# Depthwise filter vectors stored four times, and each band read from four copies

### What is the reference?

```python
def ref(x, ...):
    rep = silu(bn(conv(x, w3, 1), g1, b1, m1, v1) + bn(conv(x, w1, 0), g2, b2, m2, v2))
    y = rep + conv(x, dw7, 3, groups=256) + conv(x, dwk, 3, groups=256)
    return silu(bn(y, g3, b3, m3, v3))

out = x + ref(group_norm(x), ...)
```

### What does the change do?

The vectors get four places in memory in place of one. The first is written as before, and chunk 0 reads it alone. Then three more stores of the vectors and of their tail are issued. From chunk 1 on, partitions 0 to 29 of a band read the first copy, 30 to 59 the second, and so on, each at the same offset in its copy as before. SyncE waits ahead of the bands of chunk 1 until the copies are stored, and ScalarE waits for the same ahead of its first write of sums, as the memory that it writes held the vectors.

```diff
+COPIES = 4
@@
-    vec_d = nc.dram_tensor("band_vectors", [C // 2 + 1, BAND * 4], F16, kind="Internal").ap()
+    vec_d = nc.dram_tensor("band_vectors", [COPIES, C // 2 + 1, BAND * 4], F16, kind="Internal").ap()
@@ def load_band(n, s):
-            half = CC * BAND
+            half, part = CC * BAND, BLOCK // COPIES
             for h in range(2):
-                v = vec_d[bass.ds(n * (CC // 2) + h * (CC // 4), CC // 4)]
-                src = bass.AP(v.tensor, v.offset, [[1, BLOCK], [1, half]])
+                v = vec_d[0, bass.ds(n * (CC // 2) + h * (CC // 4), CC // 4)]
+
+                copy = (C // 2 + 1) * BAND * 4 if n else 0
+                if n == 1:
+                    sp.wait_ge(s_vec, 48 + (COPIES - 1) * 32)
+                src = bass.AP(v.tensor, v.offset, [[copy + part, COPIES], [1, part], [1, half]])
                 dst = S[s][0:BLOCK].rearrange("p c k z m -> p (c k z m)")[:, h * half:(h + 1) * half]
                 sp.dma_start(dst, src).then_inc(s_loaded[s], 16)
@@
+        def store_vectors(r):
+            sp.dma_start(vec_d[r, 0:C // 2], vech.rearrange("p k z m -> p (k z m)")).then_inc(s_vec, 16)
+            sp.dma_start(vec_d[r, C // 2:C // 2 + 1, 0:P], tail[:]).then_inc(s_vec, 16)
@@
-        sp.dma_start(vec_d[0:C // 2], vech.rearrange("p k z m -> p (k z m)")).then_inc(s_vec, 16)
-        sp.dma_start(vec_d[C // 2:C // 2 + 1, 0:P], tail[:]).then_inc(s_vec, 16)
+        store_vectors(0)
         sp.dma_start(sc_d, dscale[:]).then_inc(s_vec, 16)
         load_x(2, 2)
         sp.wait_ge(s_vec, 48)
         load_band(0, 0)
         load_scales()
+        for r in range(1, COPIES):
+            store_vectors(r)
         load_x(3, 3)
@@ def scalar
-        act.wait_ge(s_vec, 48)
+        act.wait_ge(s_vec, 48 + (COPIES - 1) * 32)
```

### What does the profiler show before the change?

How to read it: one execution, slowest core, us unless ns; L and a number is a source line. 1 busy time by engine, 2 the same in 40 slices (tenths; PEclk the granted TensorE clock), 3 DMA queues, 4 the chain that set the end, 5 groups by cost and what they waited for, 6 DMA issues and landing times.

```text
span 1661.9 us, 31393 instructions
## 1 busy us (share of the span) xinstructions
PE 1613.5 (97%) x13233; PEld 1125.9 (68%) x13233; DVE 1507.9 (91%) x2006; ACT 958.7 (58%) x1151; POOL 182.3 (11%) x186
## 2 busy tenths in 40 slices
PE   4999999999998999999999999999999999999997
PEld 4999899999984555555555555555555555555554
DVE  7888788899999999999999999999999999999984
ACT  3677677777775555555455455455455455555543
POOL 2433333335330000000000000000000000000000
PEclk9999999999999999999999999999999999999999
DMA  9899999999884554554554454455454455454443
GB/s 242 281 313 317 268 270 291 282 300 297 225 250 150 191 213 166 186 186 157 176 211 182 175 197 158 169 204 196 162 206 162 156 202 210 157 195 177 157 148 124
DMA packets 130448, 345.06 MB, mean 208 GB/s; under 512 B 22762, under 2 KB 89218, under 8 KB 130306
## 3 DMA queue, kind: packets, MB, share of 16 engines
q1 hardware_dynamic: 130306, 343.04, 62.2%
HBM read 239.97 MB, written 103.04 MB: 206 GB/s over the span
## 4 chain that ended last, share of the span: by engine, by line
PE 89%; DVE 5%; DMA 2%; issue 2%; ACT 2%; POOL 0%; DVEq 0%; POOLq 0%
PE banks L1283 67%; PE banks L574 13%; PE banks L552 9%; DMA depthwise_out<-high 2%; DVE high L825 1%; ACT high L664 1%; DVE low L976 0%; PE banks L534 0%; PE banks L529 0%; DVE bn L780 0%; ACT high L673 0%; DVE high L1482 0%; ACT high L1347 0%; DVE high L1441 0%; DVE high L1518 0%
## 5 line engine op out<-in xcount | busy, mean ns | idle before, releaser
L1283 PE MATMUL banks<-high,low 128*128 128x392 f16 x6912 | 1149.4, 328 | 8.1 <-DVE high L1482 5.1
L1283 PEld LDWEIGHTS banks<-high,low 128*128 128x128 f16 x6912 | 669.1, 97 | 488.1 <-issue 6.1
L1347 ACT ACTIVATE high<-high,bias,scale 128x784 f32<-128x784 f32 (+2 forms) x132 | 138.0, 1094 | 390.4 <-DVE high L1528 384.1
L574 PE MATMUL banks<-high 120*128 120x168 f16 (+3 forms) x4608 | 305.4, 219 | 6.1 <-issue 3.1
L574 PEld LDWEIGHTS banks<-high 120*128 120x128 f16 (+1 forms) x4608 | 299.3, 97 | 10.1 <-issue 3.6
L825 DVE TENSOR_TENSOR high<-banks,high 120x1024 f16<-120x1024 f32 x192 | 234.1, 1220 | 32.2 <-ACT high L664 31.5
L664 ACT CAST high<-banks 120x1024 f16<-120x1024 f32 x192 | 194.1, 1011 | 99.2 <-PE banks L552 99.0
L552 PE MATMUL banks<-turn,mid 128*120 128x128 f32 (+1 forms) x1536 | 208.3, 279 | 9.9 <-DVE high L825 6.2
L1307 ACT CAST high<-high 128x1680 f16<-128x1680 f32 x124 | 154.0, 1242 | 96.6 <-DVE high L1469 81.6
L1482 DVE TENSOR_TENSOR high<-high 128x1680 f16<-128x1680 f32 x124 | 181.5, 1463 | 0.0
L552 PEld LDWEIGHTS banks<-turn,mid 128*120 128x120 f32 (+1 forms) x1536 | 164.8, 136 | 12.2 <-DVE high L825 7.7
(11 more groups left out here) (124 smaller groups left out, 834.8 us busy)
## 6 DMA issues: line engine op xcount, KB each, us to landing
low<-in_x_chunks SPq DMA_DIRECT2D x64, 784.0 KB, 15.9
depthwise_out<-high SPq DMA_DIRECT2D x32, 1568.0 KB, 14.5
high<-depthwise_out SPq DMA_DIRECT2D x64, 784.0 KB, 7.2
high<-in_x SPq DMA_DIRECT2D x64, 784.0 KB, 8.8
out<-high SPq DMA_DIRECT2D x63, 784.0 KB, 3.9
high<-band_vectors SPq DMA_DIRECT2D x64, 450.0 KB, 9.0
low<-in_x SPq DMA_DIRECT2D x16, 1624.0 KB, 7.8
mid<-in_x SPq DMA_DIRECT2D x16, 1624.0 KB, 7.8
```

The costliest lines, as they stand in the source:

```text
L574: last = nc.tensor.matmul(dst, D[s][0:size, zd, c, v, :], band[:, r0:r0 + y1 - y0, 0:SW], start=(v == 0 and j == 0), stop=(v == BLOCKS - 1 ...
L1283: last = nc.tensor.matmul(acc, wt[k][:, zw, ci, dx, c * P:(c + 1) * P], U[h][:, zx, ci, PLACE[k], :, 2 * dx:2 * dx + W], start=(n == 0), s ...
L1347: done = nc.scalar.activation(dst, src, ACT.Silu, bias=bias1[:, c:c + 1], scale=scale1[:, c:c + 1])
```

### What were the times without the change?

| | |
|---|---|
| median of 3 runs | 1659.78 us (1656.86 to 1666.26) |
| the profiled execution | 1663.75 us, span 1661.9 us |
| TensorE matmuls busy | 1613.5 us (97%) |
| VectorE busy | 1507.9 us (91%) |
| ScalarE busy | 958.7 us (58%) |
| GpSimd busy | 182.3 us (11%) |
| DMA, hardware queue | 343.04 MB, 62.2% of 16 engines' span |

### Did it help?

The kernel now needs 10.4% more time.

The changed kernel takes 1828.97 us (median of 6, 1823.31 to 1844.17) against 1658.76 us for the kernel before: 1.1036 times as long, 95% interval 1.0993 to 1.1079. The prediction said no change.

What follows compares the result with a forecast made beforehand. The prediction took TensorE as the floor of the depthwise stage, until about 484 us, with DMA also near its limit. From 1659.8 us it took 3.7 off for shorter transfers and added 1 for copies: 1657 us, range 1647 to 1666.

Steps and rivals of the forecast that it cites:

- priced the band transfers by their bytes: Depthwise stage, to about 484 us: bands are 900 of 4036 KB a chunk, and the change leaves those bytes as they are.
- make no read shorter: Band reads from chunk 1 on: in the strongest case for slower, the four places bring no shorter reads; 1664 us in all.
- the term for a slower band read: Band reads of the depthwise stage: the sum 1659.8 - 3.7 + 1 holds no time for reads becoming slower.
- a backlog from the copies: DMA queue, full until 200 us: 3 us of copies lengthen depthwise_out waits, start adds 1 us; 1664 us, no separate chance.
- Quicker reads as the gain: Depthwise stage: shorter transfers free half of at most 7.3 us of TensorE idle time, 3.7 us off.
- The cost of the copies: First chunks: issuing the copies, with ScalarE and the second band waiting for them, adds 1 us on the path.
- TensorE as the floor: Depthwise stage, to about 484 us: TensorE, busy 98 to 99 us of 100, limits any gain to its idle time, 7.3 us.

### Why was the prediction wrong?

**The main cause.** The change made the kernel 170 us slower, 1828.97 against 1658.76 us. The new read of a band is written as 4 groups of 30 partitions, and that put its 120 reads on about 4 DMA engines in place of about 15. The engines are counted by the band packets in flight at once: from the second chunk on 2.4 on average against 9.1 before, and in the first chunk, ahead of all stores of sums, exactly 4 for 71% of the time when it was read in four groups, against most often 15 when it was read in one walk. With this shape alone, in one place and with no copies, the kernel took 1834.2 us against 1661.1 before; with the four copies kept but read in turn, as 30 groups of 4, it took 1655.9 us. The four places themselves cost nothing that could be measured.

**Where the time went.** Mean packet times over a whole execution add up, as an estimate that shares x and the stores evenly over 16 engines. For each chunk of 8 channels an engine has 64 packets of a store at 0.072 us and 16 of x at 0.29 us, 9.3 us. Four engines that share 240 band packets have 60 each at 0.175 us, 10.5 us more: 19.8 us, and the measured chunk is 20.8 us. Read as eight groups of 15 partitions (1704.8 us), the bands give 64 x 0.076 + 16 x 0.286 + 30 x 0.213 = 15.9 us, measured 16.8. Before, spread over 15, it is 9.1 + 16 x 0.317 = 14.2 us, measured 14.8. So the chunk became 6.0 us longer, 31 times: 186 us, near the 180.5 us by which the span grew. The mean DMA share of 0.60 is 4 full engines and 12 at about 9.3 of 20.8 us: (4 + 12 x 0.45) / 16 = 0.59.

The Trainium skill, in "DMA: Bandwidth & Descriptors", section "Why a DMA increments its semaphore by 16 and not by 1", says how many engines a transfer gets: the largest number up to 16 that divides the outermost count, other than 1, of both its access patterns. By that rule 120 and 30 give 15, 8 gives 8 and 4 gives 4. The runs agree: in the first chunk the most frequent number of band packets in flight was 15 with one walk of 120, 8 with 8 groups and 4 with 4 groups. Later, 15 was still the most frequent in the kernel before and with 30 groups, more than 8 were in flight 1.3% of the time with 8 groups, and more than 4 in 1.3% with the change.

**The step that failed.** The prediction priced the band transfers by their bytes, took these as unchanged, and let the four places do no worse than "make no read shorter". So the term for a slower band read was put at nothing, with no reason but the unchanged bytes; it measured about 6 us a chunk, 31 times. The prediction never asked how reads in the new loop order are shared out to the engines. Its strongest way to slower, a backlog from the copies, stopped at 1664 us; the real one gave 1829 us. The trace before had the material for a warning: DMA ran at a share of 0.98 to 1.00 from 120 to 400 us, and not only until 200 us as that backlog assumed, so a transfer that uses fewer engines could hardly fail to lengthen the stage.

**Quicker reads as the gain.** The prediction took 3.7 us off, half of the 7.3 us that TensorE idles in the windows from 120 to 400 us, for reads made shorter by lying in four places. They hardly were: a band packet took 310.7 ns with the four places read in turn against 316.5 ns before, and with four groups 175.1 ns at four places against 171.8 ns at one. The kernel that reads them in turn was 0.36% faster (0.16 to 0.57), and in its trace TensorE idles only 0.7 us in those windows. But in the trace of the kernel that stores the copies and reads one place in one walk it idles about 2.5 us there, less than before as well, though that kernel measured no faster. So this idle time differs between kernels that read one place, and what made the 0.36% is open. Of ScalarE's 8.7 us of waiting for stores between 30 and 484 us, 6.3 us lie in 120 to 200 us, where the prediction put them all.

**The cost of the copies.** The prediction put 1 us on the path. With the stores and waits alone the ratio was 0.9996 (0.9972 to 1.0021), which allows 1 us and is no more than noise.

**TensorE as the floor.** The prediction took TensorE as what sets the time of this stage. That held for the kernel before, where DMA was nearly at its limit too, and is why hardly anything was to be gained. It did not stay the floor once the transfers needed 20.8 us a chunk: it then waited 117.1 us for bands. TensorE was also busy 66.5 us longer with the same matmuls. That goes with a lower granted clock, 0.85 on average in 110 to 590 us against 1.00 in 100 to 480 us before, that is, stretches at 1.2 GHz in place of 2.4; the two groups of matmuls of this stage account for 65.8 us of it (345.9 against 305.4 us and 233.6 against 208.3 us). The matmuls after a wait show it in the trace of the changed kernel (start and duration, us):

```profile
231.21 1.19 PE L585 MATMUL banks<-high 120*128 120x84 f16 x18
...
239.11 2.14 PE L585 MATMUL banks<-high 120*128 120x84 f16 x18 [6.51 <-DMA high<-band_vectors]
```

Eighteen matmuls of the same shape took 1.19 us before the 6.51 us of idle time and 2.14 us after. How much of that the end feels was not separated from the wait. The sum above leaves 20.8 - 19.8 = 1.0 us a chunk for it and all else.

### What carries over to other kernels?

When an access pattern is rewritten, look at the outermost count on both sides before its bytes: a read that was spread over about 15 engines can end up on 4 without a byte being added to it. If groups are needed, put the long loop outermost and the short one inside, as the kernel with 30 groups of 4 partitions does. A DMA share well under 1 does not mean that transfers have room; count how many packets of the slow transfer are in flight at once, and do so before changing where its data lie.

### What did the runs show of the hardware?

- A mean DMA share of 0.60 fits four engines that were nearly always busy: 3 or fewer packets of any kind were in flight for only 7% of the time from 200 to 400 us, but 4 or 5 for 42%. Transfers that the diff did not touch were late too: the store of 1568 KB landed after 26.7 us in place of 14.5. That its packets on those four engines waited behind the ones of the bands is the likely reason, but no run shows it.
- A 3840 B band packet took 172 to 175 ns with four groups, 213 ns with eight and 311 to 317 ns when spread over about 15. So shorter packets went with a slower transfer. The number in flight alone does not set their length: in the first chunk, read in four groups in one place, a packet took 266 ns with about 4 in flight. What does is open.
